# The mask bias of an attention layer: made per group in the loop, or once as a DRAM table

**Trace summary.** One profiled execution on the slowest core, in us unless ns is written; L12 is line 12 of the kernel. 1 busy time (PEld: TensorE's weight loads), 2 busy tenths in 40 slices (PEclk: granted clock), 3 DMA queues, 4 the chain that ended last, 5 costly groups with the idle time before them and its releaser, 6 DMA issues. The chain is left out here.

```text
span 1599.1 us, 27379 instructions
## 1 busy us (share of the span) xinstructions
PE 1447.5 (91%) x9078; PEld 1200.0 (75%) x9094; DVE 1088.4 (68%) x2356; ACT 902.2 (56%) x1903; POOL 623.2 (39%) x747
## 2 busy tenths in 40 slices
PE   6999999999999996559789999899989999987996
PEld 4888888888888875229767878787878787766884
DVE  5676776776777776898655757575656566774886
ACT  3666666666666653660155656565656565545662
POOL 1233434334334333840113333333433342445885
PEclk9999999999999998899899999999999999998998
DMA  8544444444444422000064444444444444320111
GB/s 260 176 157 133 140 153 131 160 130 153 133 154 130 151 77 78 25 0 0 18 202 134 133 131 131 133 131 136 133 129 133 135 124 135 106 68 1 33 33 40
DMA packets 198329, 182.27 MB, mean 114 GB/s; under 512 B 14144, under 2 KB 195392, under 8 KB 198208
## 3 DMA queue, kind: packets, MB, share of 16 engines
q1 hardware_dynamic: 197632, 180.60, 35.9%
q10 hardware_dynamic: 576, 0.13, 0.0%
HBM read 95.43 MB, written 84.93 MB: 113 GB/s over the span
## 5 line engine op out<-in xcount | busy, mean ns | idle before, releaser
L911 POOL TENSOR_TENSOR PN<-E,RC 128x512 f32<-128x512 f32 (+1 forms) x384 | 336.3, 904 | 581.7 <-DVE RC L869 581.7
L823 DVE TENSOR_REDUCE MX<-pS 128x6 f32<-128x462 f32 (+1 forms) x384 | 221.9, 578 | 256.2 <-PE pS L573 256.0
L608 PE MATMUL pO<-work,PT 128*128 128x128 f32 (+1 forms) x2560 | 333.9, 278 | 15.9 <-ACT PT L711 15.9
L662 ACT ACTIVATE G<-pP 128x308 f32<-128x308 f32 (+1 forms) x488 | 209.0, 429 | 244.8 <-PE pP L514 244.4
L608 PEld LDWEIGHTS pO<-work,PT 128*128 128x128 f32 (+1 forms) x2560 | 312.4, 194 | 23.0 <-issue 20.5
L573 PE MATMUL pS<-G,XT 128*128 128x462 f32 (+1 forms) x768 | 324.4, 507 | 0.0
L702 ACT ACTIVATE E<-E 128x462 f32<-128x462 f32 (+1 forms) x384 | 209.6, 546 | 151.0 <-DVE E L833 142.3
L512 PE MATMUL pP<-Chi,Ahi 128*128 128x308 f32 x496 | 240.4, 485 | 1.4 <-ACT G L662 1.2
L593 PE MATMUL pT<-ident,PN 128*128 128x128 f32 (+1 forms) x1280 | 203.8, 278 | 32.7 <-POOL PN L911 31.7
L833 DVE TENSOR_TENSOR E<-pS,MX 128x462 f32<-128x462 f32 (+1 forms) x384 | 223.6, 582 | 9.1 <-issue 0.2
L711 ACT ACTIVATE PT<-pT 128x512 f32<-128x512 f32 (+1 forms) x384 | 200.5, 523 | 47.4 <-PE pT L593 47.3
(11 more groups left out here) (194 smaller groups left out, 1948.7 us busy)
## 6 DMA issues: line engine op xcount, KB each, us to landing
values<-ST SPq DMA_DIRECT2D x256, 256.0 KB
work<-values SPq DMA_DIRECT2D x512, 128.0 KB
values<-ST SPq DMA_DIRECT2D x64, 208.0 KB
work<-values SPq DMA_DIRECT2D x128, 104.0 KB
C<-in_ctx SPq DMA_DIRECT2D x32, 154.0 KB
out<-s_O SPq DMA_DIRECT2D x16, 256.0 KB, 2.3
work<-in_L_xattn_Wq SPq DMA_DIRECT2D x2, 512.0 KB, 7.5
work<-in_L_xattn_Wkv SPq DMA_DIRECT2D x2, 512.0 KB, 8.0
```

What stands on the lines that cost most here:

```text
L608: last = nc.tensor.matmul(pO[:, 0:CH], PT[0:rows, c, :], V[(t - 1) % VRING][0:rows, tile, CH * hh:CH * hh + CH], start=c == 0, stop=c == C ...
L662: return nc.scalar.activation(G[0:live, g % 2, :, head, :], bank[0:live, 0:KEYCOLS].rearrange("p (b k) -> p b k", k=KEYS), ACT.Copy)
L823: nc.vector.tensor_reduce(MX[:, h0:h1], pS[u][:, 0:(h1 - h0) * KEYS].rearrange("p (h k) -> p h k", k=KEYS), X_AXIS, ALU.max).then_inc(max_ ...
L911: nc.gpsimd.tensor_tensor(out, e, scale, ALU.mult).then_inc(prob_ready, 1)
```

**Starting point.**

| | before |
|---|---|
| time, median of 3 runs | 1602.4 us (1601.57 to 1603.79) |
| the profiled execution: time / span | 1600.68 us / 1599.1 us |
| mean granted TensorE clock, share of full | 0.968 |
| TensorE matmul busy | 1447.5 us (91%) |
| VectorE / ScalarE / GpSimd busy | 1088.4 / 902.2 / 623.2 us |
| DMA | 182.27 MB, 114 GB/s |

**Reference program.**

```python
x = x + tanh(g_xattn[0]) * _L0_xattn_ref(_layernorm(x), ctx_1024, Wq, Wk, Wv, Wo, bo)
x = x + tanh(g_ffn[0]) * _L0_ffn_ref(_layernorm(x), ...)
x = x + tanh(g_xattn[1]) * _L1_xattn_ref(_layernorm(x), ctx_1024, mask_BxS2_bf1, Wq, Wkv, Wout, b_out)
x = x + tanh(g_ffn[1]) * _L1_ffn_ref(_layernorm(x), W_fc, W_proj)

def _L1_xattn_ref(x, context, mask, Wq, Wkv, Wout, b_out):
    ...
    sim = jnp.einsum('bhid,bhjd->bhij', q, k) * SCALE
    sim = jnp.where(mask[:, None, None, :], sim, max_neg)   # mask: 64 x 77, bool
    attn = jax.nn.softmax(sim, axis=-1)
    out = jnp.einsum('bhij,bhjd->bhid', attn, v)
    ...
```

**Patch.** The mask of all 64 batches is loaded in the second layer's fold, where VectorE makes the bias of all batches, heads and keys in one operation (64 partitions, 1232 elements each); SyncE stores it to a DRAM table `bias` and waits for the store. In the attention, one DMA per group copies four rows of the table (4928 elements) into the last partition of `G`. The mask loads, the bias work of VectorE and the four copies per group in the loop are gone, with their semaphores.

```diff
@@ fold_weights @@
+            M8 = tmp.enter_context(nc.sbuf_tensor("M8", [BATCH, KEYS], U8))
+            MB = tmp.enter_context(nc.sbuf_tensor("MB", [BATCH, HEADS, KEYS], F32))
...
+            if layer == 1:
+                sp.dma_start(M8[:, :], w["mask"].rearrange("o (b k) -> (o b) k", k=KEYS)).then_inc(m_in, 16)
             sp.wait_ge(padded, CTX)
             for g in range(CTX):
                 load_context(sp, ctx, ctx_dram, g)
+            if layer == 1:
+                sp.wait_ge(bias_made, 1)
+                sp.dma_start(p["bias"], MB[:, :, :].rearrange("b h k -> b (h k)")).then_inc(p["bias_sent"], 16)
+                sp.wait_ge(p["bias_sent"], 16)
...
                                         ALU.subtract).then_inc(centred, 1)
+                dve.wait_ge(m_in, 16)
+                nc.vector.tensor_scalar(MB[:, :, :], M8[:, :].unsqueeze(1).to_broadcast([BATCH, HEADS, KEYS]),
+                                        MASKED, -MASKED, ALU.mult, ALU.add).then_inc(bias_made, 1)
@@ attention, SyncE @@
-            def load_mask(g):
-                sp.dma_start(M8[0:1, g % 2, :], mask_dram[0:1, g * KEYCOLS:(g + 1) * KEYCOLS]).then_inc(m_in[g % 2], 16)
...
-            def place_mask(g):
-
-                sp.wait_ge(bias_ready, g + 1)
-                for b in range(GROUP):
-                    sp.dma_start(G[CH - 1:CH, g % 2, b, :, :],
-                                 MB[0:1, g % 2, b * KEYS:(b + 1) * KEYS].unsqueeze(1).to_broadcast([1, HEADS, KEYS])
-                                 ).then_inc(bias_in[g % 2], 16)
+            def place_bias(g):
+
+                sp.dma_start(G[CH - 1:CH, g % 2, :, :, :].rearrange("o b h k -> o (b h k)"),
+                             p["bias"][g * GROUP:(g + 1) * GROUP, :].rearrange("b n -> (b n)").unsqueeze(0)
+                             ).then_inc(bias_in[g % 2], 16)

             if layer == 1:
-                load_mask(0)
-                load_mask(1)
-                place_mask(0)
-                place_mask(1)
+                place_bias(0)
+                place_bias(1)
...
-                if layer == 1 and t % GROUP == 0 and 1 <= group < GROUPS - 1:
-                    sp.wait_ge(bias_ready, group)
-                    load_mask(group + 1)
                 if layer == 1 and t % GROUP == 1 and 1 <= group < GROUPS - 1:
                     sp.wait_ge(score_ready, group * 3 * GROUP)
-                    place_mask(group + 1)
+                    place_bias(group + 1)
@@ attention, TensorE @@
-                        pe.wait_ge(bias_in[half], 16 * GROUP * (group // 2 + 1))
+                        pe.wait_ge(bias_in[half], 16 * (group // 2 + 1))
@@ attention, VectorE @@
-            def mask_bias(g):
-                dve.wait_ge(m_in[g % 2], 16 * (g // 2 + 1))
-                if g >= 2:
-                    dve.wait_ge(bias_in[g % 2], 16 * GROUP * (g // 2))
-                nc.vector.tensor_scalar(MB[0:1, g % 2, :], M8[0:1, g % 2, :], MASKED, -MASKED,
-                                        ALU.mult, ALU.add).then_inc(bias_ready, 1)
...
-            if layer == 1:
-                mask_bias(0)
-                mask_bias(1)
...
-                if b == 3 and cur and layer == 1 and group + 2 < GROUPS:
-                    mask_bias(group + 2)
@@ program @@
+        p["bias"] = nc.dram_tensor("bias", (BATCH, HK), F32, kind="Internal").ap()
+        p["bias_sent"] = s.enter_context(nc.semaphore("bias_sent"))
```

More of the change, by code:

```diff
@@ L155, in fold_weights @@
             centred = tmp.enter_context(nc.semaphore("centred"))
+            m_in, bias_made = tmp.enter_context(nc.semaphore("m_in")), tmp.enter_context(nc.semaphore("bias_made"))
+            M8 = tmp.enter_context(nc.sbuf_tensor("M8", [BATCH, KEYS], U8))
+            MB = tmp.enter_context(nc.sbuf_tensor("MB", [BATCH, HEADS, KEYS], F32))
         sem = {n: tmp.enter_context(nc.semaphore(f"{n}_{layer}")) for n in
@@ L348, in tile_rows, with attention @@
     return 128 if t < TILES - 1 else PAIR * TAIL
-def attention(nc, p, layer, ctx, ctx_dram, mask_dram):
+def attention(nc, p, layer, ctx, ctx_dram):
     with ExitStack() as s:
@@ L383, in attention @@
         RC = sb("RC", [128, 2, HEADS])
-        if layer == 1:
-            M8 = sb("M8", [1, 2, KEYCOLS], U8)
-            MB = sb("MB", [1, 2, KEYCOLS])
         pS = [ps(f"pS{u}", [128, 512]) for u in range(3)]
@@ L396, in attention @@
         if layer == 1:
-            m_in, bias_ready = [sem("m_in0"), sem("m_in1")], sem("bias_ready")
             bias_in, one_done = [sem("bias_in0"), sem("bias_in1")], sem("one_done")
@@ L1624, in program, with folded @@
              {"q": a["L1_xattn_Wq"], "k": a["L1_xattn_Wkv"][0:INNER], "v": a["L1_xattn_Wkv"][INNER:2 * INNER],
-              "o": a["L1_xattn_Wout"], "turn": "o", "bias": a["L1_xattn_b_out"], "gate": a["g_xattn"][1:2]})
+              "o": a["L1_xattn_Wout"], "turn": "o", "bias": a["L1_xattn_b_out"], "gate": a["g_xattn"][1:2],
+              "mask": a["mask_BxS2_bf1"]})
         loaded = [{n: s.enter_context(nc.semaphore(f"w_{n}_{layer}")) for n in "qkvo"} for layer in range(2)]
         p["spent"] = []
+        p["bias"] = nc.dram_tensor("bias", (BATCH, HK), F32, kind="Internal").ap()
+        p["bias_sent"] = s.enter_context(nc.semaphore("bias_sent"))
         p["values"] = nc.dram_tensor("values", (2, TILES, HEADS // 2, 128, 2 * CH), F32, kind="Internal").ap()
-        def folded(layer, mask, ffn=None):
+        def folded(layer, ffn=None):
             with ExitStack() as f:
@@ L1636, in folded @@
                 fold_weights(nc, p, layer, w[layer], loaded[layer], ctx, a["ctx_1024"], ffn)
-                attention(nc, p, layer, ctx, a["ctx_1024"], mask)
+                attention(nc, p, layer, ctx, a["ctx_1024"])
         spiking = {"W_fc": a["L1_ffn_W_fc"], "W_proj": a["L1_ffn_W_proj"], "gate": a["g_ffn"][1:2],
@@ L1647, in program @@
                    "inv": f.enter_context(nc.sbuf_tensor("inv", [128, 2, FC], F32))}
-            folded(0, None, ffn)
+            folded(0, ffn)
             quantised_ffn(nc, p, ffn, w[1], loaded[1], spiking)
-        folded(1, a["mask_BxS2_bf1"])
+        folded(1)
         spiking_ffn(nc, p, spiking, out)
```

**Outcome.** Run time went down by 3.1%.

| | before | after |
|---|---|---|
| time, median of 4 runs (before: with a fourth run) | 1601.99 us (1599.57 to 1603.79) | 1552.05 us (1550.8 to 1552.56) |
| ratio, 95% interval | | 0.9688 [0.9671, 0.9705] |
| profiled execution, span | 1599.1 us | 1550.8 us |
| mean granted TensorE clock | 0.968 | 0.977 |
| TensorE matmul busy | 1447.5 us | 1429.7 us |

The kernel is 3.1% faster, 49.9 us by the medians, 48.3 us by the spans of the two profiled executions. Where the time went is read stage by stage. The first fence has the residuals of the second layer after the change (duration in ns, then first and last start), which answer to the second line of the earlier trace rows.

A forecast was written before the change was run, and what follows sets the result against it. TensorE was taken as the bound, held up in the second attention layer by the mask chain. Savings of 42.5 (loop) + 2.5 (start) - 1 (fold) = 44.0 us gave 1558.4 us, range 1550 to 1571.

The forecast's parts named there:

- The bound and the chain: Second attention layer: TensorE bound, held by mask DMA, VectorE's bias and sum, GpSimd's probabilities; seven of 14 waits reach it.
- The size of the loop's gain: Second layer's loop: 42.5 us saved, its excess over the unmasked first layer, 25.5 us of it direct stalls.
- The layer's start: Second layer's start: eight bias placements held the queue 5.05 us ahead of the first value stores; half, 2.5 us, saved.
- The fold: Second layer's fold: one added VectorE operation, about 1.42 us, and a store hidden behind context work; 1 us charged.
- The other side: Attention loop: each group's row lands after its first score, 14 stalls add 42.5 us, 1644.9 us; chance of slower 0.02.

**Why the prediction was right, with two small terms off.**

**The main cause.** The second layer's loop was slow because VectorE, ahead of the sum that the probabilities need, waited for a mask load that SyncE issued too late: the load stood in SyncE's program behind the value stores of the very slot that wanted it and the fetches for the next. Without that wait the 64 residuals span 556.1 us instead of 599.3 us; this is 43.2 of the 48.3 us between the profiled executions. Two runs from either side show it. With the mask loaded once, and all bias work and bias copies still in the loop, the loop of the old kernel took 556.1 us. With only seven late loads and a bare wait for them put into the new kernel, the loop took 597.6 us and the kernel 1594.37 us, against 1552.05 us.

**The bound and the chain: right.** The prediction had TensorE as the bound, held by the chain from mask load to bias, to VectorE's sum, to GpSimd's probabilities, and it said that seven of the fourteen waits reached TensorE. Two runs show that. With only the seven long waits put back into the new kernel (61.8 us of VectorE's time) it took 42.3 us more; with only the seven short ones (11.5 us, at most 2.1 us each) it took 1552.85 us, which is not measurably more. In the old kernel's long wait that ended at 1103.46 us the sum came 7.57 us behind the exponentials and TensorE stood 3.52 us: some 4 us of the delay were taken up on the way.

**The size of the loop's gain: right.** The prediction read it from the unmasked first layer, 42.5 us shorter; it was 43.2 us. It split this into 25.5 us of stalls and what follows them, slow matmuls included, and both parts show: TensorE stood 27.4 us less, and the same 3457 matmuls took 15.8 us less. What the second part is shows in the old kernel's busy times, three microseconds each, around one stall (PE busy first, granted clock third from the end):

```profile
1101.00:1104.00 3.00, 2.18 (x10) 1.46 (x8) 0.54 (x2) 0.24 (x1) 0.00 (x0) 1.00 0.57 184
1104.00:1107.00 3.00, 0.30 (x2) 0.33 (x3) 2.97 (x6) 0.28 (x1) 1.52 (x2) 0.95 0.00 1
1107.00:1110.00 3.00, 2.92 (x11) 2.14 (x10) 2.90 (x12) 2.65 (x6) 1.10 (x2) 0.50 0.26 87
1110.00:1113.00 3.00, 3.00 (x28) 3.00 (x26) 1.86 (x3) 1.67 (x5) 1.69 (x2) 0.98 0.43 127
```

TensorE is nearly idle from 1104 to 1107 us, and in the next 3 us its granted clock is 0.50, the lower of its two levels (1.2 of 2.4 GHz): a 128x512 matmul takes 0.63 us there (at 1108.44 us) and 0.39 us ahead of the stall (at 1101.61 us). It is so behind all seven stalls of the old loop, which lasted 2.93 to 4.21 us: in the 3 us after each the mean granted clock was 0.50 to 0.77. The new kernel has a mean of 1.00 over the loop. The Trainium skill describes this in "TensorE: Matmul & The Clock Gate", section "HAM oscillation — how this bites in real kernels": in a loop whose matmuls wait long enough for a transfer at each step, each step starts at the lower clock. The trace agrees, with 0.50 behind a stall of 3.52 us; here TensorE waited for GpSimd, at the end of the chain that the mask's transfer held up.

**The layer's start: mis-sized.** The prediction counted 2.5 us, half of the 5.05 us for which eight bias copies held the queue ahead of the first value stores; no row stood behind the half. It was 4.3 us (29.75 to 25.42 us from first value matmul to first score). The copies also waited for VectorE's bias, so the first store went out 8.96 us behind the first value matmul (803.92 us), and goes out 2.28 us behind it now (796.69 us): 6.7 us sooner. In the old kernel ScalarE stood 10.7 us and VectorE 9.8 us for staging buffers that the stores had not emptied yet (760 to 870 us), and TensorE 2.47 us for ScalarE; in the new one nothing waits there for a store. Two runs of the old kernel with the mask loaded once took 29.9 us with the copies ahead of the stores and 26.1 us with the copies behind them, so it is mainly the order in the queue, and at most 0.7 us VectorE's work.

**The fold: mis-sized the other way.** The prediction charged 1 us for the table. The fold grew by 0.1 us (16.55 to 16.63 us). VectorE's operation was priced like the 1.42 us sum over as many elements; it took 0.78 us, in a stretch in which VectorE went on to idle 2.19 us for ScalarE, and the store landed at about 787 us, well before the context work ended at 793.9 us, as the prediction had it. The Trainium skill, "VectorE: DVE Perf Modes", section "Mode 2×_2P — use both read ports for one tensor", has an fp32 `tensor_scalar` at twice the rate of an operation that cannot use the mode; the trace is near that, 0.78 against 1.44 us of the sum for 1232 elements of a partition. The operation here reads bytes through a broadcast, and no run shows which mode it ran in.

**The other side.** The feared case, a group's row landing after its first score, as one long line into one partition, did not come: TensorE shows no wait for it, and its longest wait for probabilities in the layer is 1.5 us.

**What is left.** The terms by the traces are 43.2 + 4.3 - 0.1 = 47.4 us, where 44.0 us were forecast. The two profiled spans differ by 48.3 us, and most of the 0.9 us beyond the terms lies ahead of the fold (0.6 us) and behind the loop (0.2 us). The medians differ by 49.9 us; the last 1.6 us are within the scatter of the kernel before (1599.57 to 1603.79 us), and no run here settles them.

**What to carry to other kernels.**

A load of a few hundred bytes can cost 43 us where its issue stands in program order behind stores and fetches that wait for other engines: look at when a transfer is issued, not only at how long it takes, and load what does not depend on the loop ahead of it. An unmasked twin of a loop in the same kernel was a good price for what the extra work costs (42.5 us read, 43.2 us measured), since it holds the second-order costs too. A short delay of an engine off the bound may cost nothing (up to 2.1 us here), while a long one (8 to 9 us here) can cost the bound a stall and slow matmuls behind it.

**What the hardware showed that was not expected.**

- The seven stalls cost more than their length: with only the seven long waits put back into the new kernel the loop grew by 41.5 us for 24.4 us of stalls, 14.5 us of the rest as longer matmuls.
- VectorE made 64x1232 32-bit floats out of 64x77 bytes, read through a broadcast over the heads, in 0.78 us, against 0.31 us for each of the old 1x308 operations: 0.47 us for 924 more elements of a partition, 0.51 ns each. The sum over 1232 takes 1.44 us, 1.17 ns an element with its fixed part.
- One copy of four table rows (4928 floats, 19.2 KB, into one partition) held the issuing queue 0.43 us, against 0.59 us for each of the four copies that it replaced.
